# Attention that weighs g in plain fp32 on two column halves, with one product with Ww a unit, in a non-local block with a deformable convolution on eight cores

## The chip, the cores and the metric

The kernel runs on the 8 cores of one Trainium2 chip. A core has TensorE for matrix products (PE in the rows; PEld is its weight load), VectorE (DVE), ScalarE (ACT), GpSimd (POOL) and SyncE (SP), which issues most DMAs. PE writes to PSUM, which here has 8 banks of 128 partitions by 512 fp32 columns; DVE and ACT read it. The metric is the time of one execution on the device, that of the slowest core. The cores do not talk to each other: each computes one half of one of four images.

## The reference

Two layers follow each other on x of 4 x 128 x 48 x 48. What the change touches is in the first:

```python
g_x = maxpool2x2(conv1x1(x, Wg, bg)).reshape(B, Ci, -1)      # Ci = 64, 576 keys
phi_x = maxpool2x2(conv1x1(x, Wp, bp)).reshape(B, Ci, -1)
theta_x = conv1x1(x, Wt, bt).reshape(B, Ci, -1)              # 2304 queries
f = jnp.einsum('bcn,bcm->bnm', theta_x, phi_x)
a = jax.nn.softmax(f, axis=-1)
y = jnp.einsum('bnm,bcm->bcn', a, g_x).reshape(B, Ci, H, Wd)
W_y = batchnorm_train(conv1x1(y, Ww, bw), gamma, beta)       # mean and variance over all 4 images
return W_y + x
```

The second is a deformable 3x3 convolution with a mask, then batch norm with given statistics and relu. Everything is fp32. As the statistics go over all images, each core computes the attention of all four, its own first.

## The kernel before, in words

An image's 2304 queries are six units of 384; a unit is three tiles of 128 queries. Tiles are numbered n = 0 to 71 and units u = n // 3, so image 0 (the core's own) is tiles 0 to 17 and image 3 is tiles 54 to 71. Each engine has its program written out by hand; semaphores tie them together, and every queue is strictly in its own order.

For tile n, PE makes the scores of tile n + 3 (`scores`, L493: four products of 288 columns), DVE takes the row maximum (`row_max`, L1027), ACT the exponential and the row's sum (`exp`, L798), DVE the reciprocal (`invert`, L1035), POOL multiplies (`normalize`, L1272). PE then transposes the 576 weights of 128 queries in five key blocks (`turn_key_block`, L501): four full blocks of 128 keys, and a half block of 64 keys that stands twice, on both halves of the partitions. Blocks 0 and 1 go to one PSUM bank (part 0), blocks 2 to 4 to another (part 1). In images 0 to 2 two banks take turns, so that tile n + 1 can transpose into a bank only once tile n has left it; in image 3 there are three.

A plain fp32 product stands in the trace as two matmul records, a product of the type fp32r as one. The kernel uses fp32r and, to keep fp32's accuracy, splits each operand into a high and a low part. For the weighing, ACT copies a turned part as e_hi (`high_parts`, L810), DVE subtracts to get e_lo (`low_parts`, L1045). The values are g already multiplied by Ww: `project_out` (L473, L476) forms gw = g * Ww for an image as two side jobs, split by ACT (L749) and DVE (L984, L988) into gw_hi and gw_lo. A unit is then 14 fp32r products of 384 columns into one bank (`weigh`, L566): per full block e_hi by gw_hi, e_hi by gw_lo and e_lo by gw_hi, and two for the half block. They are spread over the unit's three following tiles as 5, 5 and 4. Their sum is W_y without its bias. DVE takes its statistics (`unit_stats`, L1054) and, for the core's own six units, ACT copies it out first (`copy_wy`, L821).

After the transposes of each of the first 14 tiles of an image PE does a side job for the next image: six projections for phi and g (L432 to L434), six for theta, two for gw. ACT and DVE have their parts of these jobs right behind their parts of the tile (`high_beside`, `low_beside`). When the last unit is weighed, PE runs five products that only keep it busy (L610), while DVE finishes the batch norm; the deformable stage follows.

## Time and profile before

| | us |
|---|---|
| runs: lowest, median, highest of 3 | 346.56, 357.7, 360.86 |
| the profiled execution | 344.32 |
| its span on the slowest core (8 cores: 338.8 to 342.5) | 342.5 |
| PE busy, with its share | 261.4 (76%) |
| DVE busy, with its share | 271.7 (79%) |
| ACT busy, with its share | 189.6 (55%) |
| attention of the four images, from the first transpose to the last | 24.5 to 190.4 |
| batch norm, tables, deformable stage | 190.4 to 342.5 |

The span is that from the first instruction to the last; the time is 1.8 us longer. Shares of busy time are means over two very different stages: in the attention PE, DVE and ACT all work, behind it POOL's indirect DMAs set the pace. So the stages are to be read one by one.

### The profile page before, as it was taken

To read this page: it belongs to the slowest core of one execution; us is meant where nothing else is said; L and a number is where in the kernel's file an instruction comes from. 1 tells how busy PE (TensorE), PEld (TensorE's weight loads), DVE (VectorE), ACT (ScalarE), POOL (GpSimd) and SP (SyncE) were. 2 spreads that over 40 slices of the span, in tenths; PEclk is the share of its full clock that TensorE was granted. 3 is DMA by queue.
4 is the path that set the end of the run, shared out by engine and by line. 5 is a ranking of instruction groups with operands and counts; after the bars stand their busy time and mean duration, and the time that the engine had idled before them with its cause. 6 is when DMAs were issued, how large, how long until landed. Compare 5 with 4: busy or idle time off the path is not lost.

```text
span 342.5 us, 4935 instructions; the slowest of 8 cores (338.8 to 342.5 us)
## 1 busy us (share of the span) xinstructions
PE 261.4 (76%) x1521; PEld 213.5 (62%) x1521; DVE 271.7 (79%) x580; ACT 189.6 (55%) x474; POOL 179.7 (52%) x184
## 2 busy tenths in 40 slices
PE   1899999999999999999999998934312652127556
PEld 0467988999888998889998866313101331114356
DVE  0579999899998999999999566867998556856864
ACT  1378799877897768878888472011122223322454
POOL 5246257432365332234344022877878787877870
PEclk9999999999999999999999999985555686557878
DMA  7446010000100001000000034567565656566571
GB/s 182 131 141 230 2 34 2 3 0 4 34 0 2 0 3 26 12 0 2 1 3 0 2 135 166 176 181 191 152 182 151 170 168 189 174 187 178 168 222 57
DMA packets 10113, 31.34 MB, mean 92 GB/s; under 512 B 1719, under 2 KB 2664, under 8 KB 10088
## 3 DMA queue, kind: packets, MB, share of 16 engines
q0 software_dynamic: 6480, 21.24, 21.4%
q1 hardware_dynamic: 3608, 9.80, 9.3%
q8 instruction: 12, 0.20, 0.2%
q14 instruction: 13, 0.11, 0.1%
HBM read 27.02 MB, written 3.13 MB: 88 GB/s over the span
## 4 chain that ended last, share of the span: by engine, by line
PE 44%; POOL 28%; issue 10%; DVE 9%; DMA 4%; ACT 4%; POOLq 0%; SPq 0%; DVEq 0%; ACTq 0%
POOL patch L1321 28%; PE ps L566 15%; PE ps L501 9%; PE ps L493 9%; DMA x_own<-in_x 2%; DVE e_lo L1045 2%; PE ps L432 2%; PE ps L627 2%; DVE nmax L1027 2%; PE ps L473 1%; PE ps L419 1%; PE ps L434 1%; PE ps L433 1%; DVE theta L975 1%; DMA patch<-patch_table,idx 1%
## 5 line engine op out<-in xcount | busy, mean ns | idle before, releaser
L1321 POOL DMA_INDIRECT patch<-patch_table,idx x81 | 97.4, 1202 | 33.6 <-issue 24.4
L1272 POOL TENSOR_SCALAR a_sb<-e_sb,rden 128x640 f32<-128x640 f32 x72 | 58.0, 806 | 90.6 <-DVE rden L1035 90.5
L810 ACT ACTIVATE e_hi<-ps 128x256 fp32r<-128x256 f32 (+1 forms) x144 | 60.2, 438 | 24.5 <-PE ps L501 21.4
L1045 DVE TENSOR_TENSOR e_lo<-ps,e_hi 128x256 fp32r<-128x256 f32 (+1 forms) x144 | 65.7, 482 | 6.6 <-ACT e_hi L810 4.8
L501 PE MATMUL ps<-w,a_sb 128*128 128x128 f32 x360 | 67.4, 274 | 0.5 <-DVE e_lo L1045 0.4
L677 PE MATMUL ps<-w,samp 128*128 128x128 f32 x81 | 22.1, 401 | 59.7 <-DVE samp L1239 59.6
L1226 DVE TENSOR_TENSOR patch<-patch,wts 128x512 f32<-128x512 f32 (+2 forms) x29 | 39.2, 1351 | 24.6 <-DMA patch<-patch_table,idx 24.6
L677 PEld LDWEIGHTS ps<-w,samp 128*128 128x128 f32 x81 | 13.8, 199 | 68.7 <-DVE samp L1239 68.0
L1027 DVE TENSOR_REDUCE nmax<-ps 128x1 f32<-128x576 f32 x72 | 53.9, 749 | 0.9 <-PE ps L493 0.4
L798 ACT ACTIVATE e_sb<-ps,nmax 128x576 f32<-128x576 f32 x72 | 53.2, 739 | 2.5 <-DVE nmax L1027 2.4
L493 PE MATMUL ps<-phi,theta 128*128 128x288 f32 x288 | 53.1, 306 | 0.3 <-DVE theta L975 0.2
L898 ACT ACTIVATE patch<-patch,wts 128x128 f32<-128x128 f32 x64 | 20.4, 390 | 59.0 <-DMA patch<-patch_table,idx 59.0
L501 PEld LDWEIGHTS ps<-w,a_sb 128*128 128x128 f32 x360 | 45.9, 140 | 5.9 <-issue 2.9
L566 PE MATMUL ps<-e_hi,gw_hi 128*128 128x384 f32 (+2 forms) x125 | 45.5, 367 | 1.2 <-DVE stats L1054 1.1
L493 PEld LDWEIGHTS ps<-phi,theta 128*128 128x128 f32 x288 | 43.0, 188 | 2.5 <-DVE theta L975 0.8
L566 PE MATMUL ps<-e_hi,gw_lo 128*128 128x384 f32 (+2 forms) x100 | 35.0, 353 | 0.0
L686 PE MATMUL ps<-cols,wd 128*128 128x128 f32 (+1 forms) x90 | 27.6, 456 | 6.5 <-ACT cols L909 6.5
L566 PE MATMUL ps<-e_lo,gw_hi 128*128 128x384 f32 (+2 forms) x125 | 31.2, 349 | 0.0
L1234 DVE TENSOR_TENSOR sides<-patch 128x1024 f32<-128x1024 f32 (+2 forms) x29 | 26.2, 903 | 4.8 <-ACT patch L898 1.5
L1278 POOL TENSOR_TENSOR x_lo<-x_rest,x_hi 128x384 fp32r<-128x384 f32 x18 | 18.1, 1005 | 16.7 <-ACT x_hi L780 16.4
L566 PEld LDWEIGHTS ps<-e_hi,gw_hi 128*128 128x128 f32 x125 | 23.5, 188 | 3.5 <-ACT e_hi L810 1.3
L686 PEld LDWEIGHTS ps<-cols,wd 128*128 128x128 f32 x90 | 17.6, 252 | 12.7 <-issue 6.7
(108 smaller groups left out, 374.5 us busy)
## 6 DMA issues: line engine op xcount, KB each, us to landing
x_rest<-in_x SPq DMA_DIRECT2D x6, 576.0 KB, 9.4
patch<-patch_table,idx POOLq DMA_INDIRECT x81, 3.8
patch_table<-stage SPq DMA_DIRECT2D x3, 384.0 KB, 2.5
patch_table<-stage SPq DMA_DIRECT2D x2, 512.0 KB, 2.7
phi<-phi SPq DMA_DIRECT2D x3, 288.0 KB, 3.0
x_own<-in_x SPq DMA_DIRECT2D x1, 576.0 KB, 9.0
wd<-in_w_conv SPq DMA_DIRECT2D x1, 576.0 KB, 9.0
x_own<-in_x SPq DMA_DIRECT2D x1, 384.0 KB, 7.3
```

What stands on the lines that cost most here:

```text
L493: return pe.matmul(ps[:, F_BANK[n % 2] + h, 0:MH], theta[:, u, c * CH:(c + 1) * CH], phi[:, u // UPI, part, h * MH:(h + 1) * MH], start=(p ...
L501: return pe.transpose(ps[:, turned_bank(n, part), col:col + CH], a_sb[:, n % 4, at:at + CH], ident)
L566: mm = pe.matmul(attended(u)[:, c0 * CH:c1 * CH], w[:, u // UPI, k, :], e[:, u % 2, k, c0 * CH:c1 * CH], start=(i == 0), stop=(i == len(TE ...
L677: tr = pe.transpose(ps[:, col_bank(n, i), (k - k0) * CH:(k - k0 + 1) * CH], samp[:, n % NCH, k, :], ident)
L686: mm = pe.matmul(ps[:, bank, span], wd[:, k, :], cols[:, u % 2, k, span], start=(k == 0), stop=(k == KK - 1))
L798: act.activation(e_sb[:, n % 4, :].rearrange("p (h m) -> p h m", h=2), ps[:, F_BANK[n % 2]:F_BANK[n % 2] + 2, 0:MH], ACT.Exp, bias=nmax[:, ...
L810: act.activation(e_hi[:, u % 2, k0:k1, span], ps[:, turned_bank(n, part), 0:(k1 - k0) * CH].rearrange("p (k n) -> p k n", n=CH), ACT.Copy) ...
L1027: dve.tensor_reduce(nmax[:, n % 4:n % 4 + 1], ps[:, F_BANK[n % 2]:F_BANK[n % 2] + 2, 0:MH], AX.XY, ALU.max, negate=True).then_inc(nmax_rea ...
L1045: dve.tensor_tensor(e_lo[:, u % 2, k0:k1, span], ps[:, turned_bank(n, part), 0:(k1 - k0) * CH].rearrange("p (k n) -> p k n", n=CH), e_hi[: ...
L1226: dve.tensor_tensor(products, products, wts[:, t0:t0 + 4 * taps].unsqueeze(2).to_broadcast([CH, 4 * taps, C]), ALU.mult)\
L1272: pool.tensor_scalar(a_sb[:, n % 4, :].rearrange("p (h m) -> p h m", h=2), with_twin(e_sb[:, n % 4, :]), rden[:, n % 4:n % 4 + 1], 0.0, AL ...
L1321: pool.indirect_dma_start(patch[:, n % NCH, k].rearrange("p j o -> p (j o)"), None, patches, bass.IndirectOffsetOnAxis(ap=idx[:, n * KK + ...
```

## The change

Ww is taken out of the values. g itself is turned, once an image (`turn_g`, one side job in place of two), and kept in fp32 (g_full), with a split only for the half block (g_half). ACT copies the four full blocks of a tile as they are (`copy_turned`), no low part of them is made; DVE makes the half block alone, its upper copy high and its lower copy low (`half_parts`). A unit is weighed in three terms: two pairs of plain fp32 products with 64 weight columns each, one product of a pair on PE's columns 0 to 63 and one on 64 to 127, and one fp32r product for the half block on all columns. The sums of even and odd blocks lie on the two halves of PSUM's partitions. ACT copies them to SBUF (`copy_y`), and one fp32 product with Ww, whose rows stand twice, adds the halves and multiplies (`mix`), into the same bank. `copy_wy` and `unit_stats` now wait for that product, and `copy_wy` stands behind the side job's part on ACT.

```diff
-SIDE_JOBS = ... + [("out", 0), ("out", 1)]
+SIDE_JOBS = ... + [("turn_g", 0)]
...
+            def turn_g(b):
+                pe.wait_ge(pg_ready, b + 1)
...
+                for k in range(FULL):
+                    pe.transpose(turned_g()[:, k, :], pg[CI:C, b, FULL_AT[k]:FULL_AT[k] + CH], ident[CI:C, CI:C])
+                for p0 in (0, HALF):
+                    mm = pe.matmul(turned_g()[p0:p0 + HALF, FULL, :], pg[CI:C, b, HALF_AT:HALF_AT + HALF],
+                                   ident[CI:C, CI:C], start=True, stop=True)
+                mm.then_inc(g_turned, 1)
...
             def bank_left(n, part):
...
-                        pe.wait_ge(low_done[p], m + 1)
+                        pe.wait_ge(copied[p], m + 1)
+                        if p:
+                            pe.wait_ge(low_done, m + 1)
...
-            TERMS = [(k, w, e_hi) for k in range(FULL) for w in (gw_hi, gw_lo)] + [(FULL, gw_hi, e_hi)] \
-                + [(k, gw_hi, e_lo) for k in range(MK)]
+            TERMS = 3
+            TERM_SPLIT = ((0, 1), (1, TERMS), (TERMS, TERMS))
+            FIRST_AFTER = (3, 1, 0)
+            def term(u, i, c0, c1):
+                b, at, span = u // UPI, attended(u, c0)[:, c0 * CH:c1 * CH], slice(c0 * CH, c1 * CH)
+                if i < TERMS - 1:
+                    for k in range(2):
+                        mm = pe.matmul(at[k * CI:(k + 1) * CI], g_full[:, b, 2 * i + k, :], e_full[:, u % 2, 2 * i + k, span],
+                                       start=(i == 0), stop=False)
+                else:
+                    mm = pe.matmul(at, g_half[:, b].rearrange("p h o -> p (h o)"), e_half[:, u % 2, span],
+                                   start=False, stop=True)
+                return mm
...
+            def mix(u):
+                for i, (c0, c1) in enumerate(y_parts(u)):
+                    pe.wait_ge(y_copied, u + 1 + i)
+                    pe.matmul(mixed(u)[:, c0 * CH:c1 * CH], ww, y_sb[:, c0 * CH:c1 * CH], start=True, stop=True)\
+                        .then_inc(wy_done, 1)
...
                 for k in range(MK):
                     turn_key_block(n, k)
...
+                if u >= 0 and c == NCH - 1:
+                    mix(u)
                 project_beside(n)
...
+            def copy_y(u):
+                for i, (c0, c1) in enumerate(y_parts(u)):
+                    act.wait_ge(y_done, u + 1 + i)
...
+                    act.activation(y_sb[:, c0 * CH:c1 * CH], attended(u, c0)[:, c0 * CH:c1 * CH], ACT.Copy).then_inc(y_copied, 1)
...
                 if 0 < n < TILES - 2:
                     exp(n + 2)
-                if n % NCH == 0 and 2 <= n // NCH <= UPI + 1:
-                    copy_wy(n // NCH - 2)
-                high_parts(n)
+                if n % NCH == 0 and n // NCH >= 2:
+                    copy_y(n // NCH - 2)
+                copy_turned(n)
...
                 high_beside(n)
+                if n % NCH == 0 and 2 <= n // NCH <= UPI + 1:
+                    copy_wy(n // NCH - 2)
...
-            def low_parts(n):
+            def half_parts(n):
...
+                dve.wait_ge(copied[1], n + 1)
+                dve.tensor_copy(half, turned).then_inc(half_high, 1)
+                dve.wait_ge(half_high, n + 1)
+                dve.tensor_tensor(half[HALF:CH], turned[HALF:CH], half[HALF:CH].bitcast(F32), ALU.subtract)\
+                    .then_inc(low_done, 1)
...
-                dve.wait_ge(y_done, u + 1)
+                dve.wait_ge(wy_done, u + len(y_parts(u)))
                 if u < UPI:
                     dve.wait_ge(wy_ready, u + 1)
```

In the rows below w is the tile that holds the identity, the Ww and other weights. Before, on PE, the end of a tile with a side job, its successor with five weighing terms, and the first of the tile after that:

```order
L493 MATMUL ps<-phi,theta 128x288 x3
L566 MATMUL ps<-e_hi,gw_lo 128x384
L566 MATMUL ps<-e_hi,gw_hi 128x384
L566 MATMUL ps<-e_hi,gw_lo 128x384
L501 MATMUL ps<-w,a_sb 128x128 [waits low_done0,e_ready]
L566 MATMUL ps<-e_hi,gw_hi 128x384
L501 MATMUL ps<-w,a_sb 128x128
L566 MATMUL ps<-e_lo,gw_hi 128x384 [waits low_done1,low_done0]
L501 MATMUL ps<-w,a_sb 128x128 [waits low_done1]
L501 MATMUL ps<-w,a_sb 128x128 x2
```

The same place on PE now, on to the tile that ends the unit:

```order
L559 MATMUL ps<-e_full,g_full 64x384 x2
L505 MATMUL ps<-w,a_sb 128x128 [waits low_done,copied1]
L562 MATMUL ps<-e_half,g_half 128x384 [waits low_done]
L505 MATMUL ps<-w,a_sb 128x128 x2
L497 MATMUL ps<-phi,theta 128x288 [waits exp_done]
L497 MATMUL ps<-phi,theta 128x288 x3
L505 MATMUL ps<-w,a_sb 128x128 [waits copied0,e_ready]
L505 MATMUL ps<-w,a_sb 128x128
L505 MATMUL ps<-w,a_sb 128x128 [waits low_done,copied1]
L505 MATMUL ps<-w,a_sb 128x128 x2
L590 MATMUL ps<-y_sb,w 128x384 [waits y_copied]
```

The five products of full width have given way to a pair of 64 columns among the transposes and one product for the half block; the unit's last product, L590, stands behind the transposes of its last tile and waits for ACT.

On ACT, tile 6 before, where unit 0 has been weighed:

```order
L798 ACTIVATE e_sb,den<-ps,nmax 128x576 [waits et_done,nmax_ready]
L821 ACTIVATE xp<-ps,w 128x8x48 [waits y_done]
L810 ACTIVATE e_hi<-ps 128x2x128 [waits et_done,y_done]
L810 ACTIVATE e_hi<-ps 128x3x128 [waits et_done]
L764 ACTIVATE theta<-ps,w 128x384 [waits theta_done]
```

And now:

```order
L818 ACTIVATE e_sb,den<-ps,nmax 128x576 [waits et_done,nmax_ready]
L841 ACTIVATE y_sb<-ps 128x384 [waits y_done]
L831 ACTIVATE e_full<-ps 128x2x128 [waits et_done,y_done]
L831 ACTIVATE e_full<-ps 128x2x128 [waits et_done]
L784 ACTIVATE theta<-ps,w 128x384 [waits theta_done]
L850 ACTIVATE xp<-ps,w 128x8x48 [waits wy_done]
```

The copy of y (L841) has taken the place of the copy of W_y, behind the exponential; the copy of W_y (L850) stands last in the tile, behind the copies and the side job's theta. On DVE the statistics still stand right ahead of the tile's own part:

```order
L1060 RECIPROCAL rden<-den 128x1 [waits e_ready,exp_done]
L1081 BN_STATS stats<-ps 128x6 [waits wy_ready,wy_done]
L1071 CAST e_half<-ps 128x128 [waits copied1,y_done]
L1073 TENSOR_TENSOR e_half<-ps,e_half 64x128 [waits half_high]
L1007 SCALAR_TENSOR_TENSOR theta<-ps,w,theta 64x384 [waits theta_high]
```

There L1081 waits for the product L590 and, in the own image, for L850, where it waited for the weighing before; L1071 and L1073 are what frees part 1's bank for the next tile's transposes.

## Rows read from the trace of the kernel before

**Rows 1.** The page: busy time by engine, share of the span, count of instructions.

```profile
PE 261.4 (76%) x1521; PEld 213.5 (62%) x1521; DVE 271.7 (79%) x580; ACT 189.6 (55%) x474; POOL 179.7 (52%) x184
```

**Rows 2.** Busy time by stretch, one per image: PE, PEld, DVE, ACT, POOL; PE clock.

```profile
24.50:69.50 45.00, 43.58 (x289) 39.16 (x286) 41.98 (x97) 38.49 (x96) 23.06 (x27) 1.00 0.19 61
69.50:114.10 44.60, 44.24 (x295) 40.57 (x294) 41.65 (x96) 36.27 (x92) 20.46 (x24) 1.00 0.04 8
114.10:158.40 44.30, 43.97 (x295) 40.59 (x294) 41.59 (x96) 33.46 (x83) 14.50 (x18) 1.00 0.04 8
158.40:190.40 32.00, 31.51 (x226) 30.30 (x225) 28.94 (x72) 25.57 (x67) 12.92 (x16) 1.00 0.00 1
```

**Rows 3.** The chain of waits, 158 to 192 us: start, us, what.

```profile
by line: PE ps L566 46.3%; PE ps L501 27.3%; PE ps L493 21.9%; DVE stats L1054 1.7%; ACT e_hi L810 1.5%; issue 1.3%; DVE e_lo L1045 0.6%
...
164.28 0.55 PE ps L501 x5
164.82 0.53 PE ps L493 x4
...
169.98 0.55 PE ps L501 x5
```

**Rows 4.** PE in order of time, image 3; two more products of L566 stand between.

```profile
176.59 0.33 PE L566 MATMUL ps<-e_hi,gw_hi 128*128 128x384 f32 x1
...
177.11 0.27 PE L501 MATMUL ps<-w,a_sb 128*128 128x128 f32 x1
```

**Rows 5.** Groups by line and shape: count, busy us, mean ns of one, idle before.

```profile
L450 PE MATMUL ps<-x_own,w 128*128 128x384 f32 x12 | 4.5, 494 | 0.0
...
L1045 DVE TENSOR_TENSOR e_lo<-ps,e_hi 128x384 fp32r<-128x384 f32 x72 | 39.7, 552 | 1.7 <-ACT e_hi L810 0.4
L1045 DVE TENSOR_TENSOR e_lo<-ps,e_hi 128x256 fp32r<-128x256 f32 x72 | 29.7, 412 | 4.9 <-ACT e_hi L810 4.4
...
L988 DVE TENSOR_TENSOR gw_hi<-ps,gw_hi 64x128 fp32r<-64x128 f32 x4 | 1.2, 294 | 0.1
```

**Rows 6.** PE in order of time, two plain fp32 products of 384 columns.

```profile
19.80 1.45 PE L450 MATMUL ps<-x_own,w 128*128 128x384 f32 x4
```

**Rows 7.** PE around the second gw job, tile 13: weights' rows*columns, moving operand.

```profile
58.87 0.71 PE L473 MATMUL ps<-w,pg 64*128 64x128 f32 x4
59.50 0.44 PE L476 MATMUL ps<-w,pg 64*64 64x128 f32 x4
59.87 0.40 PE L493 MATMUL ps<-phi,theta 128*128 128x288 f32 x1
```

**Rows 8.** The same, only what ran from 59.50 to 59.66 us.

```profile
59.30 0.27 PE L473 MATMUL ps<-w,pg 64*128 64x128 f32 x1
59.50 0.33 PE L476 MATMUL ps<-w,pg 64*64 64x128 f32 x2
```

**Rows 9.** ACT in order of time, tiles with theta jobs.

```profile
45.13 0.75 ACT L810 ACTIVATE e_hi<-ps 128x256 fp32r<-128x256 f32 x2
45.84 0.58 ACT L764 ACTIVATE theta<-ps,w 128x384 fp32r<-128x384 f32 x1
46.32 0.52 ACT L780 ACTIVATE x_hi<-x_rest 128x384 fp32r<-128x384 f32 x1
46.73 0.73 ACT L798 ACTIVATE e_sb<-ps,nmax 128x576 f32<-128x576 f32 x1
...
47.45 0.58 ACT L821 ACTIVATE xp<-ps,w 128x384 f32<-128x384 f32 x1
```

**Rows 10.** DVE in order of time, image 3, the statistics of a unit.

```profile
175.71 0.56 DVE L1054 BATCH_NORM_STATS2 stats<-ps 128x6 f32<-128x384 f32 x1
176.20 0.74 DVE L1027 TENSOR_REDUCE nmax<-ps 128x1 f32<-128x576 f32 x1
```

**Rows 11.** PE and DVE in order of time, the end of the attention.

```profile
193.83 0.72 PE L566 MATMUL ps<-e_lo,gw_hi 128*128 128x128 f32 x5
...
194.59 0.57 DVE L1054 BATCH_NORM_STATS2 stats<-ps 128x6 f32<-128x384 f32 x1 [2.32 <-PE ps L566]
```

More of the change, by code:

```diff
@@ L71 @@
 TPI = UPI * NCH
-SIDE_JOBS = [("phi_g", u) for u in range(UPI)] + [("theta", u) for u in range(UPI)] + [("out", 0), ("out", 1)]
+SIDE_JOBS = [("phi_g", u) for u in range(UPI)] + [("theta", u) for u in range(UPI)] + [("turn_g", 0)]
 KEY_PARTS = ((0, 2), (2, FULL + 1))
@@ L228, in deformable_nonlocal @@
         et_done = sem("et_done")
-        high_done = [sem(f"high_done{part}") for part in range(2)]
-        low_done = [sem(f"low_done{part}") for part in range(2)]
+        copied = [sem(f"copied{part}") for part in range(2)]
+        half_high = sem("half_high")
+        low_done = sem("low_done")
         y_done = sem("y_done")
+        y_copied = sem("y_copied")
+        wy_done = sem("wy_done")
         wy_ready = sem("wy_ready")
@@ L296, in side_job @@
             kind, i = SIDE_JOBS[t]
-            return kind, (i if kind == "out" else UPI * b + i), b
+            return kind, (i if kind == "turn_g" else UPI * b + i), b
         def x_unit_at(n):
@@ L486, in project_beside @@
                     project_theta(i)
-                elif kind == "out":
-                    project_out(b, i)
+                elif kind == "turn_g":
+                    turn_g(b)
             def score(n, h, part):
@@ L561, in weigh @@
                 for i in range(lo, hi):
-                    k, w, e = TERMS[i]
-                    if i == LOWS:
-                        for part in range(2):
-                            pe.wait_ge(low_done[part], NCH * u + c1)
-                    mm = pe.matmul(attended(u)[:, c0 * CH:c1 * CH], w[:, u // UPI, k, :],
-                                   e[:, u % 2, k, c0 * CH:c1 * CH], start=(i == 0), stop=(i == len(TERMS) - 1))
-                if lo < hi == len(TERMS) and c1 == NCH:
-                    mm.then_inc(y_done, 1)
+                    if i == TERMS - 1:
+                        pe.wait_ge(low_done, NCH * u + c1)
+                    mm = term(u, i, c0, c1)
+                if lo < hi == TERMS:
+                    mm.then_inc(y_done, 1)
+            def mix(u):
[3 more added lines that the diff above has]
+                        .then_inc(wy_done, 1)
             for u in range(UPI):
@@ L582, in _ @@
             scores(1)
-            project_out(0, 0)
+            turn_g(0)
             scores(2)
-            project_out(0, 1)
-            third = -(-len(TERMS) // NCH)
             for n in range(TILES):
@@ L591, in _ @@
                 u, c = (n - 1) // NCH - 1, (n - 1) % NCH
[L592 to L594 removed]
+                t0, t1 = TERM_SPLIT[c] if u >= 0 else (0, 0)
                 for k in range(MK):
                     turn_key_block(n, k)
[L597 removed]
+                    done = t0 + k - FIRST_AFTER[c]
+                    weigh(u, min(t1, max(t0, done)), min(t1, max(t0, done + 1)))
                 if n == 0:
                     scores(3)
+                if u >= 0 and c == NCH - 1:
+                    mix(u)
                 project_beside(n)
[L601 to L604 removed]
+            mix(UNITS - 2)
+            for part in y_parts(UNITS - 1):
+                weigh(UNITS - 1, 0, TERMS, *part)
+            mix(UNITS - 1)
             def stay_warm(count):
@@ L788, in high_beside @@
                         phi_high(b)
-                elif kind == "out":
-                    gw_high_part(b, i)
+                elif kind == "turn_g":
+                    g_high_part(b)
             def exp(n):
@@ L1012, in low_beside @@
                         phi_low(b)
-                elif kind == "out":
-                    gw_low_part(b, i)
+                elif kind == "turn_g":
+                    g_low_part(b)
             for u in range(UPI):
@@ L1070, in _ @@
                     continue
-                low_parts(n - 1)
+                half_parts(n - 1)
                 if n == 1:
@@ L1081, in _ @@
                     invert(n + 2)
-                if 0 <= u < UPI:
+                if u >= 0:
                     unit_stats(u)
-            low_parts(TILES - 1)
+            half_parts(TILES - 1)
             unit_stats(UNITS - 2)
```

127 lines of the change are left out of this document (48 added, 79 removed).

## The prediction

> **What bounds the kernel now.** I read the busy shares first [rows 1]: PE 76%, DVE 79%, no engine full, so the stages have to be separated. The table by image [rows 2] does that: in the attention PE is busy 43.6 of 45.0 us, 44.2 of 44.6, 44.0 of 44.3 and 31.5 of 32.0, DVE 42.0, 41.7, 41.6 and 28.9. Two engines look full. The chain of waits decides [rows 3]: over image 3, 95.5% of it is PE's weighing, transposes and scores, and a unit of three tiles takes 169.98 - 164.28 = 5.70 us. PE at its own cadence gives the same: three times scores 0.53 and transposes 0.55, and 14 weighing products of 0.173 (three products in 177.11 - 176.59 = 0.52 [rows 4]), 2.43: 5.67. So PE is the bound, with no idle time, and DVE only keeps up. In images 1 and 2 six units (34.2), twelve projections of 3 x 0.173 (6.2) and the two gw jobs (about 1.8, below) make 42.2 against 44.6 and 44.3: 2.4 and 2.1 us of waits for the other engines. Image 0 has only 14 tiles' worth of weighing (3.2 less, 39.0) and takes 45.0; some 2 of it fill the pipe, 4 are waits. The clock is 1.00 of full speed (2.4 GHz) in all four stretches [rows 2]. Behind the attention nothing changes, and its end moves everything after it.
>
> **The change, part by part.**
>
> 1) *PE's weighing.* A pass of a plain fp32 product over 384 columns is 0.32: four records take 1.45, the last 0.49 [rows 5, 6], (1.45 - 0.49) / 3. Two passes are 0.64 a product. Do two products on the two column halves run at once? The only such pair now is the half block of the gw job: two records had started by 59.66, all four were over by 59.87, and 0.37 for two products of 128 columns [rows 7, 8] is hardly more than one (2 x 0.11, a third of 0.32 each). One after the other they would need 0.43 for the passes alone. So the ends are 0.64 and 1.28 a pair; I take 0.64, by the row of the same kind. But changing the array's shape costs: from L473 to L476 the step is 0.20 where a pass is 0.11 [rows 8], so 0.09 is lost on entry and again on leaving. Behind a change the first weights load in the open: of 128 columns 0.11 (L473's three steps make 0.44, not 0.33 [rows 7, 8]), of 64 about 0.06 (0.37 = 0.21 + 0.09 + the rest). A pair among transposes: 0.64 + 0.09 + 0.06 + 0.09 + 0.11 = 0.99. A unit: two pairs 1.98, the half block 0.17, the product with Ww 0.64: 2.79 against 2.43, +0.36. Times the 22 units done within the tiles: **+7.9**.
>
> 2) *The side jobs.* gw costs 1.00 for its second part, 0.63 for the first [rows 7], and entries of 0.09: 1.8 an image. `turn_g`: entry and weights 0.2, four transposes at 0.11, a change, and the pair of rows 7 with 0.37: 1.1. Four images: **-2.8**.
>
> 3) *The product with Ww waits for ACT.* This wait is new. It stands in PE's queue behind the transposes of tile n (n = 6, 9, ... 69), and needs `copy_y`, which ACT does behind the tile before's last copy and behind exp(n + 2). Count from the start of the last transpose of tile n - 1. It ends at 0.27; ACT follows 0.04 later (as DVE after PE at 194.55 [rows 11]); the copy of 256 columns takes about 0.27 (of the 0.71 for 256 and 384 [rows 9]), exp 0.72 (46.73 to 47.45), `copy_y` of 384 columns between 0.38 and L821's 0.58, I take 0.5; PE can go on at 1.84. PE itself is there at 0.11 + 0.53 + 0.55 = 1.19: it waits 0.65, with weights in the open 0.7. That holds where tile n - 1 has no side job: n = 15, 18, 33, 36, 51, 54 and five more in image 3: 11 x 0.7 = 7.7. A projection of 0.52 hides all but 0.15: n = 6, 21, 24, 39, 42: 0.8. Behind a theta job ACT first does theta (its result at 0.84, then 0.48) and mostly a copy of x (0.41) [rows 9]: waits of 0.85 (n = 45, 48) and 1.27 (n = 9, 12, 27, 30): 6.8. Sum **+15.3**. `copy_y` at nothing would need ACT a whole exp earlier, and ACT stands idle before these copies only because it waits for PE's transposes.
>
> 4) *The transposes of tile n + 1 wait for DVE.* In images 0 to 2 the third transpose of tile n + 1 needs part 1's bank, which DVE's `half_parts(n)` leaves; ahead of it in DVE's queue are the statistics, and these now wait for the product with Ww. It starts 0.11 behind the last transpose and its result is there at 0.11 + 0.32 + 0.49 = 0.92; then 0.04, statistics 0.49 [rows 10], cast and subtraction each 0.29 (L988's size; between the reciprocal-sized 0.15 and L1045's 0.41 [rows 5]) with 0.04 behind: PE goes on at 2.15. PE is there at 0.11 + 0.64 + 0.52 + 0.53 + 0.22 = 2.02 with a projection, 1.50 without: 0.1 at six tiles, 0.65 at n = 33 and 51. For the own image's units ACT's `copy_wy` (0.58 + 0.04 [rows 9]) comes between: n = 18, 21: 0.74 each, n = 15: 1.27. At n = 6 and 9 theta stands ahead of it on ACT: its result at 1.44, + 0.52, + 0.62, + 0.49, + 0.70 = 3.77: 1.75 each; n = 12, with `turn_g`: 1.55. Sum **+9.9**. In image 3 a third bank takes this away.
>
> 5) *DVE.* It loses 0.55 + 0.41 a tile [rows 5] and gets two instructions of 0.29. That shortens no tile that PE paces; it can take part of the present waits. Those are 2.4 + 2.1 + 4 = 8.5, mostly at tiles that the new waits fill anyway; I count 5 of them as gone: **-5**.
>
> 6) *The end.* Between the last transpose (190.4) and the last statistics (194.59) lie 4.2. Now: copies to 1.1, product with Ww to 1.8, two pairs of 256 columns and the half block to 3.1, the same for 128 columns to 4.0, then `copy_y` of 128 columns, a last product and its result to 5.0: **+0.8**.
>
> Sum: 7.9 - 2.8 + 15.3 + 9.9 - 5 + 0.8 = +26.1. On the profiled execution's 344.3 that is **370 us**. That execution lies 0.7% under the lowest of the three runs shown and 4% under their median.
>
> **Rivals.**
>
> *The halves do not overlap as I take it.* If A's second pass must start before B's first, a pair is three passes, not two: +0.32 at 44 pairs, 14.1, so 384; one after the other +0.64: 398. The Trainium skill ("TensorE: Matmul & The Clock Gate", Packing small matmuls) says that matmuls start and end strictly in program order, which for products stored as two passes each would give the three passes. Against it: rows 7 and 8, where two records start by 59.66 and four end in 0.44, for weights of 64 rows and operands of 128 columns; 128 rows are not shown. Chance 0.13.
>
> *The waits are hidden.* If ACT or DVE gets to its copies earlier than counted, parts 3 and 4 vanish and with them the credit of 5 stays: 344.3 + 7.9 - 2.8 + 0.8 - 5 = 345. For it: ACT is busy only 36 of 44.6 us [rows 2]. Against it: the idle time lies where ACT waits for PE, and the order in the queues is fixed. Chance 0.14.
>
> *Faster: DVE is the real bound in images 0 to 2.* For it: DVE is busy 93% there. Then each of 54 tiles loses 0.96 - 0.58 = 0.38: -20.5, so 324. It decides only if DVE's work a tile is longer than PE's with its new waits. Against it: image 3, where PE alone explains 5.70, and six such units with side jobs all but fill images 1 and 2. Chance 0.05.
>
> **Numbers.** My forecast, 370, has 0.68; its own range is 356 (half of parts 3 and 4) to 383. Range for 8 in 10: 350 to 390. Its upper end takes in the overlap rival's three passes, and runs that lie some 4% above the profiled execution as two of the three shown do; below it lie the faster rival and most of the one with hidden waits, under 2 in 10. 2% of 344 is 7 us, about what a measurement can tell from no change: faster 0.06 (DVE, and a little of the hidden waits), same 0.12, slower 0.82.
>
> **What would show it.** On PE, the four records of a pair should start two by two, 0.32 apart; the product with Ww should have idle time ahead of it that ends with ACT's y_sb, about 0.7 in image 3, where a unit should take 5.70 + 0.36 + 0.7 = 6.8. In image 0 the chain should run from that product over ACT's xp and DVE's stats and e_half to a transpose, at tiles 7, 10 and 13. The gap from last transpose to last statistics should be 5.0. I am wrong if a unit of image 3 stays under 6.2, or if pairs take 1.3.

## The result

The changed kernel takes 373.6 us (median of 4 runs, 372.8 to 375.7). Its ratio to the kernel before is 1.078, 95% interval 1.072 to 1.084; disturbed runs (here 357.7 and 360.9 of before) are left out of it and of the times below. The other two of before are 346.6 and 347.7, so it is slower by 26 to 27 us. The forecast was 370, with a chance of 0.82 for slower. On the chips of the experiments before has medians of 346.4 to 347.0.

The profiled execution of after took 373.22, its span 371.4, against 344.32 and 342.5. The page's busy times, the line that answers to [rows 1]:

```profile
PE 267.3 (72%) x1430; PEld 174.7 (47%) x1430; DVE 255.7 (69%) x576; ACT 185.0 (50%) x495; POOL 181.8 (49%) x184
```

PE is busy 6 us longer, DVE 16 less, and this execution is 29 longer: most of the loss is idle time. From the first transposes to the last statistics it is 170.0 before (24.56 to 194.59) and 197.1 now (23.85 to 220.94): 27.1 us of it lie in the attention. The stretches of the four images, first transpose to first transpose (the last one to its last transpose), answer to [rows 2]: busy time of PE, PEld, DVE, ACT, POOL, then the granted clock.

```profile
23.90:77.20 53.30, 43.74 (x263) 30.68 (x264) 37.05 (x94) 36.21 (x98) 22.64 (x27) 1.00 0.16 55
77.20:128.20 51.00, 45.61 (x274) 31.52 (x273) 37.63 (x94) 35.41 (x97) 20.42 (x25) 1.00 0.03 7
128.20:176.90 48.70, 45.67 (x275) 31.59 (x274) 37.57 (x94) 32.00 (x88) 14.51 (x19) 1.00 0.03 7
176.90:215.84 38.94, 35.07 (x213) 22.71 (x211) 27.31 (x73) 25.42 (x74) 13.22 (x17) 1.00 0.01 1
```

The images take 8.3, 6.4, 4.4 and 6.9 us more than before. The clock is 1.00 of full speed (2.4 GHz) as before, so it has no part in this. PE was busy 99% of image 1 [rows 2] and is now busy 89%. What it waits for is in the list of waits of PE in the attention, which names only the longer idle stretches; before first, then after (what waited, for what: us in total, times, longest):

```profile
PE ps L566 <- DVE stats L1054: 1.1, 3, 0.5
PE ps L432 <- DVE pg L955: 0.6, 1, 0.6
PE ps L501 <- DVE e_lo L1045: 0.4, 2, 0.2
```

```profile
PE ps L505 <- DVE e_half L1073: 12.5, 17, 1.7
PE ps L590 <- ACT y_sb L841: 8.2, 12, 1.0
...
```

2.1 us have become 22.3, with 1.6 in four small rows that are left out here. The two large rows are the two waits of the prediction: the third transpose waits for DVE's half block, the product with Ww for ACT's copy of y. A unit of image 3 on PE, in order of time, answers to [rows 3, 4]:

```profile
192.78 0.60 PE L505 MATMUL ps<-w,a_sb 128*128 128x128 f32 x4
193.31 0.87 PE L559 MATMUL ps<-e_full,g_full 128*64 128x384 f32 x4
194.10 0.33 PE L505 MATMUL ps<-w,a_sb 128*128 128x128 f32 x1
...
194.81 0.38 PE L505 MATMUL ps<-w,a_sb 128*128 128x128 f32 x2
...
197.00 0.71 PE L505 MATMUL ps<-w,a_sb 128*128 128x128 f32 x5
198.21 0.91 PE L590 MATMUL ps<-y_sb,w 128*128 128x384 f32 x2 [0.50 <-ACT y_sb L841]
...
199.50 0.60 PE L505 MATMUL ps<-w,a_sb 128*128 128x128 f32 x4
```

From start to start a unit takes 199.50 - 192.78 = 6.72 where it took 5.70. From a pair's four records (L559, x4) to the next transpose it is 0.79: two passes of 0.32 and 0.15 more, where three passes alone would be 0.96. Ahead of L590 PE is idle: the transposes before it started at 197.00 and take 0.55, so it could have started at 197.55, and it starts at 198.21. In image 0 the other wait is worst. Tiles 6 and 7, PE, ACT and DVE, in order of time:

```profile
39.90 0.91 PE L590 MATMUL ps<-y_sb,w 128*128 128x384 f32 x2
...
41.38 0.58 ACT L784 ACTIVATE theta<-ps,w 128x384 fp32r<-128x384 f32 x1 [0.89 <-PE ps L445]
41.70 0.38 PE L505 MATMUL ps<-w,a_sb 128*128 128x128 f32 x2
41.86 0.57 ACT L850 ACTIVATE xp<-ps,w 128x384 f32<-128x384 f32 x1
...
42.53 0.57 DVE L1081 BATCH_NORM_STATS2 stats<-ps 128x6 f32<-128x384 f32 x1 [1.25 <-ACT xp L850]
...
43.01 0.27 DVE L1071 CAST e_half<-ps 128x128 fp32r<-128x128 f32 x1
43.32 0.29 DVE L1073 TENSOR_TENSOR e_half<-ps,e_half 64x128 fp32r<-64x128 f32 x1
43.76 0.41 PE L505 MATMUL ps<-w,a_sb 128*128 128x128 f32 x2 [1.67 <-DVE e_half L1073]
```

Read it upwards: PE stands 1.67 at its third transpose for e_half; that stood behind the statistics; these waited 1.25 for ACT's copy of W_y, which stood behind theta, and that behind a projection which PE did after L590.

### The profile page after: what moved, and what is told of

Read it like the earlier page. It is cut to its first block, busy times and chain, and to the rows that moved or that the text cites. A ratio compares the mean times of both kernels' runs of the same rounds, so it can differ in the third digit from the quotient of the medians.

```text
span 371.4 us, 4822 instructions; the slowest of 8 cores (366.1 to 371.4 us)
## 1 busy us (share of the span) xinstructions
PE 267.3 (72%) x1430; PEld 174.7 (47%) x1430; DVE 255.7 (69%) x576; ACT 185.0 (50%) x495; POOL 181.8 (49%) x184
## 4 chain that ended last, share of the span: by engine, by line
PE 43%; POOL 23%; issue 12%; DVE 10%; ACT 7%; DMA 3%; POOLq 1%; DVEq 0%; SPq 0%; ACTq 0%
POOL patch L1345 23%; PE ps L505 11%; PE ps L559 10%; PE ps L497 6%; PE ps L590 5%; ACT e_sb L818 2%; DMA x_own<-in_x 2%; PE ps L430 2%; DVE e_half L1073 2%; DVE patch L1250 2%; DVE e_half L1071 2%; PE ps L649 1%; PE ps L443 1%; PE ps L445 1%; DVE sides L1258 1%
## 5 line engine op out<-in xcount | busy, mean ns | idle before, releaser
L1345 POOL DMA_INDIRECT patch<-patch_table,idx x81 | 99.7, 1231 | 33.4 <-issue 24.4
L505 PE MATMUL ps<-w,a_sb 128*128 128x128 f32 x360 | 71.0, 282 | 13.3 <-DVE e_half L1073 12.5
L831 ACT ACTIVATE e_full<-ps 128x256 f32<-128x256 f32 x144 | 53.9, 386 | 49.3 <-PE ps L505 48.2
L497 PE MATMUL ps<-phi,theta 128*128 128x288 f32 x288 | 54.8, 312 | 0.7 <-ACT e_sb L818 0.5
L559 PE MATMUL ps<-e_full,g_full 128*64 128x384 f32 (+2 forms) x200 | 41.6, 498 | 0.3 <-ACT e_full L831 0.3
L1071 DVE CAST e_half<-ps 128x128 fp32r<-128x128 f32 x72 | 20.5, 284 | 28.9 <-ACT e_full L831 28.8
L590 PE MATMUL ps<-y_sb,w 128*128 128x384 f32 (+2 forms) x50 | 21.3, 510 | 8.2 <-ACT y_sb L841 8.2
L1081 DVE BATCH_NORM_STATS2 stats<-ps 128x6 f32<-128x384 f32 x24 | 13.5, 564 | 19.3 <-PE ps L590 10.2
L708 PEld LDWEIGHTS ps<-cols,wd 128*128 128x128 f32 x90 | 15.7, 223 | 15.4 <-issue 8.1
L1073 DVE TENSOR_TENSOR e_half<-ps,e_half 64x128 fp32r<-64x128 f32 x72 | 21.2, 294 | 2.5
```

Of the source, the lines that this page charges most:

```text
L497: return pe.matmul(ps[:, F_BANK[n % 2] + h, 0:MH], theta[:, u, c * CH:(c + 1) * CH], phi[:, u // UPI, part, h * MH:(h + 1) * MH], start=(p ...
L505: return pe.transpose(ps[:, turned_bank(n, part), col:col + CH], a_sb[:, n % 4, at:at + CH], ident)
L559: mm = pe.matmul(at[k * CI:(k + 1) * CI], g_full[:, b, 2 * i + k, :], e_full[:, u % 2, 2 * i + k, span], start=(i == 0), stop=False)
L590: pe.matmul(mixed(u)[:, c0 * CH:c1 * CH], ww, y_sb[:, c0 * CH:c1 * CH], start=True, stop=True)\
L708: mm = pe.matmul(ps[:, bank, span], wd[:, k, :], cols[:, u % 2, k, span], start=(k == 0), stop=(k == KK - 1))
L831: act.activation(e_full[:, u % 2, k0:k1, span], ps[:, turned_bank(n, part), 0:(k1 - k0) * CH].rearrange("p (k n) -> p k n", n=CH), ACT.Cop ...
```

## The experiments

The theory: three prices add up, changes of the array's shape around the pairs, PE's wait for the copy of y, and PE's wait for DVE's half block behind the statistics. The rivals are those of the prediction (the halves do not overlap; DVE is the real bound), and one more: that a wait taken away comes back elsewhere. All but one of the kernels are edits of the changed one.

**Copy of y ahead of the exponential.**

```diff
-                if 0 < n < TILES - 2:
-                    exp(n + 2)
                 if n % NCH == 0 and n // NCH >= 2:
                     copy_y(n // NCH - 2)
+                if 0 < n < TILES - 2:
+                    exp(n + 2)
```

> The changed kernel (373.6 us) with copy_y ahead of exp(n + 2) in ACT's queue, so that y need not wait for an exponential. Theory (PE waits for ACT's copy of y): the 9.1 us that PE now waits ahead of the product with Ww shrink to 0 where tile n - 1 had no theta job, and to about 0.5 at n = 9, 12, 27, 30; with the weights' load in the open about 8 us less: 365 or 366. Rival (PE's own work of pairs and shape changes makes the loss, the waits only fill time that another wait would take): under 2 us less, 372 to 374, with the wait moved to the transposes.

366.3 us (366.1 to 366.6), 1.056 of before: 7.3 less than after. In the list of waits, its rows for the two places:

```profile
PE ps L505 <- DVE e_half L1073: 12.8, 18, 1.7
PE ps L590 <- ACT y_sb L841: 1.5, 4, 0.9
```

8.2 us of waits have become 1.5, the other wait stays as it was, and the time falls by about as much as the list: this wait is worth its size.

**Statistics behind the half block.**

```diff
                 half_parts(n - 1)
...
+                u = (n - 1) // NCH - 2 if (n - 1) % NCH == 0 else -1
+                if u >= 0:
+                    unit_stats(u)
                 low_beside(n - 1)
-                u = n // NCH - 2 if n % NCH == 0 else -1
...
-                if u >= 0:
-                    unit_stats(u)
```

> The changed kernel with a unit's statistics behind half_parts of the same tile in DVE's queue. Theory (the next tile's third transpose waits for half_parts, which stands behind the statistics): of the 11.4 us that PE waits at the third transposes of tiles 7, 10, 13 ... the part of the units that are not the core's own goes (3.1 us), and that of the own units shrinks by half, as the next unit's first pair still waits for the statistics and these for copy_wy: about 7 us less, 366 to 367. Rival (the waits only fill time): 372 to 374.

368.8, a single run, so without an interval: 4.8 less than after. Its rows of the list:

```profile
PE ps L559 <- DVE stats L1081: 4.2, 10, 0.9
PE ps L505 <- DVE e_half L1073: 3.6, 8, 0.5
```

The transposes' wait fell by 12.5 - 3.6 = 8.9, but 4.2 came back: the next unit's first pair needs the bank that the statistics leave, and these are later now. 8.9 - 4.2 = 4.7 is about what the time shows, as far as a single run can; from the first transposes to the last statistics it is 191.2 in place of 197.1, 5.9 less.

**All three orders: both edits, and the copy of W_y ahead of theta on ACT.**

```diff
-                high_beside(n)
                 if n % NCH == 0 and 2 <= n // NCH <= UPI + 1:
                     copy_wy(n // NCH - 2)
+                high_beside(n)
```

> The changed kernel with three queue orders changed at once: copy_y ahead of the exponential, copy_wy ahead of the side job's part on ACT, statistics behind half_parts on DVE. Theory: the two gains add, and the own units lose their wait almost wholly: 8 + 11 = 19 us less, 353 to 356; what stays against the kernel before (347) is PE's own work of +7.9 - 2.8 and a few waits. Rival (PE's own work makes the loss): 368 to 374.

363.4 (363.3 to 363.4), 1.047 of before. 10 us were gained, about half of the 19 that were expected. The row that was not expected to grow:

```profile
PE ps L559 <- DVE stats L1081: 5.7, 12, 1.2
```

In image 3, where no transpose waited for the half block, the statistics now stand behind an e_half that comes late: a unit takes 6.86 there (2.20 + 1.84 + 2.82 from transpose to transpose of its three tiles), 0.14 more than in after. I had counted that placement as a gain in all images.

**The same, with the statistics of image 3 where they were.**

```diff
-                if u >= 0:
+                if 0 <= u and n - 1 < 54:
                     unit_stats(u)
...
+                if n >= 54 and n % NCH == 0:
+                    unit_stats(n // NCH - 2)
```

> The kernel with all three moves, but in image 3 the statistics stand again ahead of DVE's half_parts; images 0 to 2 keep them behind. If the run with all three moves fell short because the unit's first pair there waited for the statistics (0.73 to 0.80 a unit in image 3, where a third bank makes the transposes indifferent to half_parts), that wait goes for the six units of image 3: 6 x 0.75 = 4.5 off 363.4, so 358 to 360, and a unit of image 3 takes 6.1 instead of 6.9. If the shortfall lay elsewhere (in ACT, say), the time stays at 363 or rises towards 368, the time with the copy of y moved alone and a little more.

358.6 (358.4 to 359.1), 1.035 [1.033, 1.037]; the wait of L559 for the statistics falls to 1.5, and a unit of image 3 takes 6.07. This settles 4.8 us of a miss of some 9. Most of the rest is at six tiles (15, 18, 33, 36, 51 and 54) that none of the three moves touches. The last of them, here:

```profile
164.60 0.52 PE L505 MATMUL ps<-w,a_sb 128*128 128x128 f32 x3 [0.54 <-DVE e_half L1073]
164.96 0.81 PE L590 MATMUL ps<-y_sb,w 128*128 128x384 f32 x2
```

PE stands 0.54 at the tile's own third transpose, as in the changed kernel. The 6.07 of image 3 against 5.70 is the price of the change on PE nearly free of waits.

**Full width.** Each pair becomes one plain fp32 product with 128 weight columns, so that the array keeps its shape; the odd blocks are left out.

```diff
-                    for k in range(2):
-                        mm = pe.matmul(at[k * CI:(k + 1) * CI], g_full[:, b, 2 * i + k, :], e_full[:, u % 2, 2 * i + k, span],
-                                       start=(i == 0), stop=False)
+                    mm = pe.matmul(at, g_full[:, b, 2 * i:2 * i + 2, :].rearrange("p k o -> p (k o)"), e_full[:, u % 2, 2 * i, span],
+                                   start=(i == 0), stop=False)
```

> The changed kernel with each pair on the column halves replaced by one plain fp32 product of 128 weight columns (the odd key blocks are left out, two blocks of g stand side by side as weights of the even ones): the same passes, but no change of the array's shape. Theory (a change costs 0.31 us a pair, all on PE's path, as the tiles with pairs have no wait): 0.31 x 44 = 13.6 us less, 360. Rival (the shape change is hidden, as weights load ahead): under 2 us less, 372 to 374. If the halves did not run side by side at all, the full width would save 0.64 more a pair: 332.

358.5 (358.1 to 358.9), 1.033 [1.030, 1.037]: 15.1 less than after. Of this, 13.6 lie between the first transposes and the last statistics (183.5 in place of 197.1), 0.65 of them behind the last transposes. The pairs of 23 units stand among the transposes, 46 and not the 44 that the prediction counted: 12.95 / 46 = 0.28 a pair. The other 1.5 us lie ahead of the attention and behind it, where the cores of one execution differ by more than that (point 6 below). The same piece of PE's order as above:

```profile
187.53 0.60 PE L505 MATMUL ps<-w,a_sb 128*128 128x128 f32 x4
187.97 0.83 PE L558 MATMUL ps<-e_full,g_full 128*128 128x384 f32 x2
188.64 0.27 PE L505 MATMUL ps<-w,a_sb 128*128 128x128 f32 x1
...
189.29 0.38 PE L505 MATMUL ps<-w,a_sb 128*128 128x128 f32 x2
```

From the first transposes to the next tile's it is 1.76; with the pair it was 194.81 - 192.78 = 2.03. So 0.27 here, and 0.30 at the second pair, is what a pair costs over one product of full width: 0.09 on entering (0.53 from the first transposes to the pair, 0.44 to the plain product), the rest behind it. The Trainium skill ("TensorEngine Tiling (Array Packing)", Key Properties) says that changing the tiling mode drains the TensorE; these rows agree in so far as each change costs PE time, and give that price.

**Both products of a pair on the same half** (the upper half's sum is left out, and the half block's product starts the sum anew).

```diff
-                        mm = pe.matmul(at[k * CI:(k + 1) * CI], g_full[:, b, 2 * i + k, :], e_full[:, u % 2, 2 * i + k, span],
-                                       start=(i == 0), stop=False)
+                        mm = pe.matmul(at[0:CI], g_full[:, b, 2 * i + k, :], e_full[:, u % 2, 2 * i + k, span],
+                                       start=(i == 0 and k == 0), stop=(i == 1 and k == 1))
...
-                                   start=False, stop=True)
+                                   start=True, stop=True)
```

> The changed kernel with both products of a pair on column half 0 (the sum of the upper half is left out, and the half block's product starts anew), so that they cannot run side by side; shape changes, waits and all else stay. Theory (two products on two halves take one product's time): one after the other costs 0.64 more a pair, 0.64 x 44 = 28 us more, less what other waits give back: 397 to 402. Rival (the halves already run as three passes, not two): 0.32 more a pair, 14 us, 387. Rival (the halves do not overlap): no change, 373.

403.4 (402.5 to 404.3), 1.164 [1.159, 1.170]: 29.8 more than after.

```profile
208.15 1.50 PE L559 MATMUL ps<-e_full,g_full 128*64 128x384 f32 x4
209.58 0.33 PE L505 MATMUL ps<-w,a_sb 128*128 128x128 f32 x1
```

1.43 from start to next where the halves took 0.79: a whole product of 0.64 more, and 29.8 / 46 = 0.65 a pair in the time. So on two halves the second product costs nothing, and the overlap rival falls, in its form with three passes (0.32 more a pair) as in that with four. The start times in the trace agree: on two halves the four records start at 193.307, 193.314, 193.680 and 193.687, two by two; on one half at 208.146, 208.519, 208.842 and 209.164, one by one. The Trainium skill ("TensorE: Matmul & The Clock Gate", Packing small matmuls) says that matmuls start and end in program order. The rival took the passes as queued product by product; then the rule would put the first product's second pass ahead of the second product's first, and two starts 7 ns apart would not occur. So either the rule does not hold for these passes, or they are queued in turns; the records do not tell which product each belongs to, so this stays open. The measurement decides the price: two passes, not three.

**A lighter DVE in the kernel before**: low parts of one block per part only; the others are left at zero.

```diff
-                    dve.tensor_tensor(e_lo[:, u % 2, k0:k1, span],
-                                      ps[:, turned_bank(n, part), 0:(k1 - k0) * CH].rearrange("p (k n) -> p k n", n=CH),
-                                      e_hi[:, u % 2, k0:k1, span].bitcast(F32), ALU.subtract).then_inc(low_done[part], 1)
+                    at = (k1 - 1 - KEY_PARTS[part][0]) * CH
+                    dve.tensor_tensor(e_lo[:, u % 2, k1 - 1, span], ps[:, turned_bank(n, part), at:at + CH],
+                                      e_hi[:, u % 2, k1 - 1, span].bitcast(F32), ALU.subtract).then_inc(low_done[part], 1)
```

> The kernel before, where DVE makes the low part of only one key block per part (two subtractions of 128 columns a tile in place of 256 and 384; the low parts of the other blocks are left out and stand at zero). Theory (PE is the bound of the kernel before; its own waits for the other engines before transposes sum to some 4 us): 2 to 5 us less than 347. Rival (DVE is the real bound in images 0 to 2): 0.38 x 54 = 20 us less, 327.

341.6 (341.2 to 342.1), 0.986 [0.982, 0.990] of before, 4.8 us less. Its group on DVE (count, busy, mean ns, idle before):

```profile
L1046 DVE TENSOR_TENSOR e_lo<-ps,e_hi 128x128 fp32r<-128x128 f32 x144 | 38.8, 285 | 20.3 <-ACT e_hi L810 18.8
```

Against [rows 5] DVE lost 39.7 + 29.7 - 38.8 = 30.6 us of work and the kernel 4.8 of time. DVE was not the bound, and the rival of 324 falls.

**Both pairs together**, in the unit's first following tile, with the half block behind them; the copy of y one tile earlier, at the head of ACT's tile; the product with Ww ahead of its tile's transposes in place of behind them; the copy of W_y ahead of the copies of turned blocks.

```diff
-                t0, t1 = TERM_SPLIT[c] if u >= 0 else (0, 0)
+                if u >= 0 and c == NCH - 1:
+                    mix(u)
                 for k in range(MK):
                     turn_key_block(n, k)
-                    done = t0 + k - FIRST_AFTER[c]
-                    weigh(u, min(t1, max(t0, done)), min(t1, max(t0, done + 1)))
+                    if u >= 0 and c == 0 and k >= FULL - 1:
+                        weigh(u, 0 if k < FULL else 2, 2 if k < FULL else TERMS)
...
-                if u >= 0 and c == NCH - 1:
-                    mix(u)
...
+                if n % NCH == 2 and n // NCH >= 1:
+                    copy_y(n // NCH - 1)
                 if 0 < n < TILES - 2:
                     exp(n + 2)
-                if n % NCH == 0 and n // NCH >= 2:
-                    copy_y(n // NCH - 2)
+                if n % NCH == 0 and 2 <= n // NCH <= UPI + 1:
+                    copy_wy(n // NCH - 2)
                 copy_turned(n)
...
-                if n % NCH == 0 and 2 <= n // NCH <= UPI + 1:
-                    copy_wy(n // NCH - 2)
...
-            copy_y(UNITS - 2)
```

> The changed kernel put in another order: both pairs and the half block stand together in the unit's first following tile (one change of the array's shape, not two), copy_y leads ACT's queue in the second, the product with Ww stands ahead of the third tile's transposes, and copy_wy back ahead of that tile's copies. Theory: a unit's products cost 2.42 us as before (two passes each of two pairs 1.28, one change 0.31, half block 0.17, product with Ww 0.64), no wait for y or for the statistics is left, turn_g keeps its 2.8 us and the start its 0.7, and the end costs 0.8: 341 to 346, that is 0.98 to 1.0 of the kernel before (347). Rival (the plain products cost more than their passes and changes, or DVE's half block holds up the transposes wherever the order puts it): 352 or more.

361.3 (360.7 to 362.5), 1.044 [1.040, 1.048]: 12.3 less than after, under half of what was expected. The wait for the copy of y has no row any more, but:

```profile
PE ps L505 <- DVE e_half L1071: 9.3, 23, 0.7
PE ps L497 <- ACT e_sb L817: 3.2, 11, 0.5
```

PE in tile 7, in order of time:

```profile
40.58 0.41 PE L505 MATMUL ps<-w,a_sb 128*128 128x128 f32 x2 [0.55 <-DVE e_half L1071]
40.92 1.51 PE L559 MATMUL ps<-e_full,g_full 128*64 128x384 f32 x8
```

PE stands idle 0.55 ahead of the third transpose while the pairs, 1.44 us of work, stand behind it in its queue. What I had overlooked is that weighing products ahead of the third transpose also give ACT and DVE the time to empty the bank; the next run tests this.

**The pairs earlier**: behind the second transpose.

```diff
-                    if u >= 0 and c == 0 and k >= FULL - 1:
+                    if u >= 0 and c == 0 and k in (1, FULL):
```

> The kernel with both pairs together, but the pairs stand behind the second transpose of their tile in place of the fourth; the half block stays behind the fifth. Theory: the run with pairs together fell short because nothing stood any more between a tile's second and third transposes, so that PE waited there for ACT's copy and DVE's e_half of the tile before (13.7 us in images 0 to 2). With 1.44 us of pairs ahead of the third transposes, the waits at the 18 such tiles that open a unit go, some 8 to 10 us of the 13.7: 351 to 354. Image 3, which has a third bank, keeps its unit of 6.2. Rival: the pairs then wait for the statistics in the same place instead of the transposes, as the first pair did when the statistics were moved back: no gain, 360 to 362.

352.7 (351.7 to 353.7), 1.019 [1.017, 1.022]: 8.6 less, for moving the two pairs by two transposes. The transposes' row of the list, 9.3 before this step:

```profile
PE ps L505 <- DVE e_half L1071: 2.5, 8, 0.4
```

**The exponential ahead of the copy of y again**, in that kernel.

```diff
-                if n % NCH == 2 and n // NCH >= 1:
-                    copy_y(n // NCH - 1)
                 if 0 < n < TILES - 2:
                     exp(n + 2)
+                if n % NCH == 2 and n // NCH >= 1:
+                    copy_y(n // NCH - 1)
```

> As the run before this one, with the copy of y back behind the exponential in ACT's tile. In image 3 with pairs together PE waited 0.33 a unit ahead of the scores for an exponential that stood behind the copy of y (0.37). If that is where the rest of the image-3 unit went, a unit falls from 6.2 to 5.9 and the whole by 22 x 0.33 at most, 3 to 7 us, to 345 to 350, provided the product with Ww still finds its copy ready (copy at 0.45 later than now, needed about 1 us later). Rival: the copy of y is then late, the wait moves to the product with Ww, and the time is the same or up to 7 us longer.

353.7 (352.3 to 353.8), 1.019 [1.016, 1.022]: nothing gained. The scores' wait for the exponential fell from 3.2 to 0.5, and in its place stands:

```profile
PE ps L559 <- DVE stats L1079: 2.7, 9, 0.5
```

Neither theory had named that: the copy of y was in time (0.3 in all), but the pairs caught up with the statistics.

**Statistics ahead of the row maximum**, in that kernel.

```diff
+                if u >= 0:
+                    unit_stats(u)
                 if n + 3 < TILES:
                     row_max(n + 3)
                 if n + 2 < TILES:
                     invert(n + 2)
-                if u >= 0:
-                    unit_stats(u)
```

> The run with the exponential first, and DVE's statistics of a unit now stand ahead of the row maximum of their tile in place of behind the reciprocal. In that run the wait ahead of the scores had moved to the unit's first pair, which waited 0.45 a unit in image 3 (2.7 in all) for statistics that stood behind a row maximum (0.76) and a reciprocal although their product with Ww had been over for 1.2 us. If nothing else is late, a unit of image 3 falls from 6.38 to 5.93 and the whole by 3 to 6 us: 347 to 350. Rival: the row maximum, now 0.5 later, makes the exponential and the scores late by as much, so that the wait only changes place once more: 352 to 355.

349.9 (348.8 to 351.3), 1.008 [1.005, 1.011] of before. That wait is gone from the list, and a unit of image 3, again by PE's order, takes 175.81 - 169.96 = 5.85:

```profile
169.96 0.71 PE L505 MATMUL ps<-w,a_sb 128*128 128x128 f32 x5
...
171.34 1.51 PE L559 MATMUL ps<-e_full,g_full 128*64 128x384 f32 x8
...
173.89 0.71 PE L505 MATMUL ps<-w,a_sb 128*128 128x128 f32 x5
...
175.81 0.38 PE L505 MATMUL ps<-w,a_sb 128*128 128x128 f32 x2
```

The same instructions in another order give back 24 of the 27 us. A part is that joined pairs change the array's shape less often: the two tiles that hold both pairs and the half block take 173.89 - 169.96 = 3.93 here, and 197.00 - 192.78 = 4.22 in the changed kernel. That is 0.29 a unit, some 7 us over 23 units by this estimate; the rest is waits. Three us are left. No run separates them: a unit still takes 0.15 more than the 5.70 of before, the list of waits has 5.0 where before had 2.1, and the shorter side job works against both. None of the versions that compute everything beats the kernel before.

## Why the prediction came out as it did, step by step

The time, 373.6, is 1% above the forecast, inside both ranges. A part of the 3.6 is the base: the forecast started from the profiled 344.3, and the undisturbed runs take 346.6 and 347.7. The change itself was put at 26.1, and the attention takes 27.1 longer. Term by term (a wait is counted as the prediction counts it, by how much later than undisturbed PE starts the instruction in question: L590 0.55 behind its tile's first transposes, a third transpose 0.22 behind them):

| term | predicted | by the trace |
|---|---|---|
| 1, weighing on PE | +7.9 | +8.1 |
| 2, side jobs | -2.8 | -3.9 |
| 3, wait for the copy of y | +15.3 | +15.9 |
| 4, wait for the half block | +9.9 | +11.3 |
| 5, DVE's relief | -5 | -5.2, a remainder |
| 6, the end | +0.8 | +0.9 |

The sizes are good; one cause is not, in term 3.

1) *PE's weighing.* It held. A unit nearly free of waits takes 6.07 where 5.70 + 0.36 was predicted, 22 x 0.37 = 8.1. A pair among transposes was put at 0.99; a tile with one pair takes 2.03, less 0.53 for its scores and 0.55 for its transposes: 0.95. Over the bare 0.64 that is 0.31, against 0.35 predicted and 0.28 by the run at full width.

2) *The side jobs.* The gain was put too small. `turn_g` was put at 1.1. From L590 to the next tile's first transposes it is 63.58 - 61.46 = 2.12 at tile 12, with `turn_g` between, and 199.50 - 198.21 = 1.29 in image 3 without: 0.83. The credit is 4 x (1.8 - 0.83) = 3.9.

3) *The wait for the copy of y.* The size held. L590 starts later than 0.55 behind its tile's first transposes by 1.27 at n = 9, 12, 27 and 30 (1.27 predicted) and by 0.85 at n = 45 and 48 (0.85); in image 3 by 0.66 at four of five units (0.7) and by 1.19 at the last. At tile 9 PE reads:

```profile
48.86 1.00 PE L505 MATMUL ps<-w,a_sb 128*128 128x128 f32 x5
50.68 0.91 PE L590 MATMUL ps<-y_sb,w 128*128 128x384 f32 x2 [0.81 <-ACT y_sb L841]
```

50.68 - 48.86 - 0.55 = 1.27. The list of waits has 0.81 of it: it counts the idle stretch right ahead of L590, and the transposes before it had been held up too, 1.00 long in place of 0.71. Its row of 8.2 also has nothing of the eleven tiles that follow, so it is no measure of this term. The step that failed is the cause at the other eleven tiles, 5.3 us together. At n = 15, 18, 33, 36, 51 and 54 L590 is 0.73 late (0.7 predicted). At tile 33 PE reads:

```profile
120.82 0.38 PE L505 MATMUL ps<-w,a_sb 128*128 128x128 f32 x2
121.74 0.52 PE L505 MATMUL ps<-w,a_sb 128*128 128x128 f32 x3 [0.54 <-DVE e_half L1073]
122.09 0.85 PE L590 MATMUL ps<-y_sb,w 128*128 128x384 f32 x2
```

L590 does not wait at all, because PE has already stood 0.54 at the third transpose of the same tile, for the half block of the tile before. So this time is lost to DVE: the count of PE's own way to L590 (0.11 + 0.53 + 0.55) had left out that in images 0 to 2 a bank must be free for it. The same holds at n = 6, 21, 24, 39 and 42, where L590 is 0.14 to 0.21 late (0.15). That the sizes agree there is luck: at the six tiles a wait for DVE of nearly the same length runs beside that for the copy (0.66 where, in image 3, the copy alone holds PE). It shows when the copy of y comes early: the six tiles keep their 0.73, as at tile 54 of the run with statistics by image (164.96, with its first transposes at 163.68).

4) *The wait for the half block.* The chain over ACT's xp, DVE's stats and e_half stands in the rows at tile 7, link by link. The third transposes there and at tile 10 are 1.83 late (1.75 predicted), 1.30 at tile 13 (1.55), 1.37, 0.84 and 1.03 at tiles 16, 19 and 22 (1.27, 0.74, 0.74), 0.67 and 0.68 at tiles 34 and 52 (0.65), 0.55 at tiles 25 and 43 and 0.16 at four more (0.1). Over all it is 11.3, somewhat more than predicted. The list's 12.5 is not the same count: it holds the six tiles of point 3 too (6 x 0.54 = 3.2), and leaves out short waits.

5) *DVE's relief.* The stock that it was taken from, 8.5 us of present waits, is there, though the list of before names 2.1. Two tiles of before with the same instructions on PE, 39 and 45, each with the start of the next tile:

```profile
121.38 0.71 PE L501 MATMUL ps<-w,a_sb 128*128 128x128 f32 x5
...
123.49 0.27 PE L501 MATMUL ps<-w,a_sb 128*128 128x128 f32 x1
...
136.34 0.92 PE L501 MATMUL ps<-w,a_sb 128*128 128x128 f32 x5
...
139.23 0.30 PE L501 MATMUL ps<-w,a_sb 128*128 128x128 f32 x1
```

One takes 2.11, the other 2.89, and the list has no row for the second. Each tile set against the shortest of its kind, the kernel before loses 8.0 in this way, and 3.9 with the lighter DVE; this is an estimate from the starts of the tiles. How much of it the changed kernel gained no run separates: the -5.2 in the table is what is left of 27.1 when the other terms are taken off, and holds their errors too.

6) *The end.* It held: 215.84 to 220.94 is 5.1, against 5.0 predicted and 4.2 before [rows 11]:

```profile
216.96 0.91 PE L590 MATMUL ps<-y_sb,w 128*128 128x384 f32 x2 [0.85 <-ACT y_sb L841]
...
220.94 0.57 DVE L1081 BATCH_NORM_STATS2 stats<-ps 128x6 f32<-128x384 f32 x1 [2.46 <-PE ps L590]
```

From the last statistics to the end of the span it is 150.5 after and 147.9 before, and nothing changed there. These 2.6 us lie within the spread of cores: over the eight cores of the same executions this stretch takes 146.0 to 151.8 after and 145.7 to 149.6 before.

The rivals: the overlap rival fell with the run on one half, the faster one with the lighter DVE. Hidden waits (345) were right in one way: not as the queues stood, but 349.9 shows that another order wins nearly all of that time back.

The expectations missed twice by much, with three orders changed and with the pairs together, twice by little (the statistics behind the half block, and both products on one half, 403.4 where 397 to 402 stood), and once by the place (the exponential first). Where an order was changed and the time missed, a wait had been taken away at its full price, and the next in line behind it (the statistics, the transposes' bank) had not been looked up.

## What to carry to other kernels

Before work is taken out of a queue, look at what it hides: fourteen short products spread among the transposes were also the time in which two other engines emptied a bank, and the same work in three blocks left that time open. A step that now runs over three engines (weigh, copy, multiply, then statistics) is put in each queue by when its input is ready and who needs its output next; here order alone was worth 24 of 27 us, and one placement served images with two banks and hurt the one with three. When a wait goes, write down what stands behind it and how much later that may be, or the next run will tell.

## What the runs showed of the hardware

Two plain fp32 products with 64 weight columns on the two column halves cost what one does: 0.79 to the next transpose, against 1.43 on the same half, and their records start two by two, 7 ns apart. The change of shape costs nearly a pass of 0.32: 0.27 to 0.30 on PE for a pair among transposes, by the rows with and without it, and 0.28 by the length of the attention. Putting two pairs together saves one such change, 4.22 - 3.93 = 0.29 a unit.
